# The first loads issued by ScalarE, and the first layer's node products placed ahead of the turn of the step tables, in a four-layer graph network

**Profiler page.** One profiled execution on the slowest core, in us unless ns is written; L12 is line 12 of the kernel. 1 busy time (PEld: TensorE's weight loads), 2 busy tenths in 40 slices (PEclk: granted clock), 3 DMA queues, 4 the chain that ended last, 5 costly groups with the idle time before them and its releaser, 6 DMA issues. The chain is left out here.

```text
span 2666.3 us, 33840 instructions
## 1 busy us (share of the span) xinstructions
PE 1774.1 (67%) x8170; PEld 1176.5 (44%) x8171; DVE 1437.3 (54%) x2776; ACT 1097.3 (41%) x2880; POOL 1460.0 (55%) x1110
## 2 busy tenths in 40 slices
PE   1788878857588488888888882879744444444440
PEld 0666656522234366666666661534422222222220
DVE  4698767601113499999999996750322222222224
ACT  0344444400003378778788772100233333333330
POOL 3466744300002888878888775000047777777775
PEclk9799999977799699999999996699865555555555
DMA  3354454696574699999999997047044444444442
GB/s 85 107 206 168 160 144 167 264 404 249 245 308 160 155 249 254 241 246 250 252 253 250 245 246 199 13 174 288 31 121 107 106 105 108 107 106 105 106 108 70
DMA packets 418065, 477.41 MB, mean 179 GB/s; under 512 B 100082, under 2 KB 364406, under 8 KB 412818
## 3 DMA queue, kind: packets, MB, share of 16 engines
q1 hardware_dynamic: 335793, 407.27, 50.0%
q0 software_dynamic: 82144, 68.71, 12.0%
HBM read 313.55 MB, written 161.10 MB: 178 GB/s over the span
## 5 line engine op out<-in xcount | busy, mean ns | idle before, releaser
L348 POOL DMA_INDIRECT big<-rel_table,relT x425 | 514.3, 1210 | 427.8 <-SPq L623 298.4
L348 POOL DMA_INDIRECT big<-u_table,srcT x425 | 574.0, 1351 | 138.6 <-issue 122.2
L1413 DVE TENSOR_TENSOR_SCAN big<-big,PS 128x375 f32<-128x375 bf16 (+1 forms) x170 | 147.0, 865 | 517.3 <-PE PS L785 517.3
L785 PE MATMUL PS<-ident,big 125*128 125x125 f32 x425 | 182.9, 469 | 358.9 <-ACT big L985 358.3
L724 PE MATMUL PS<-big,xT 125*128 125x250 f32 x1488 | 359.5, 390 | 72.1 <-ACT PS L1130 44.5
L724 PEld LDWEIGHTS PS<-big,xT 125*128 125x128 f32 x1488 | 272.2, 192 | 159.1 <-issue 133.0
L319 POOL TENSOR_TENSOR xT<-xT,tmp 125x1024 f32<-125x1024 f32 x93 | 176.2, 1895 | 202.0 <-DVE xT L1496 201.8
L785 PEld LDWEIGHTS PS<-ident,big 125*128 125x128 f32 x425 | 77.4, 182 | 466.1 <-ACT big L985 439.8
L985 ACT ACTIVATE big<-big,weightT 125x128 f32<-125x128 f32 x425 | 159.8, 397 | 230.6 <-DMA big<-rel_table,relT 230.1
L749 PE MATMUL PS<-big,x 125*32 125x500 f32 (+3 forms) x700 | 190.9, 613 | 51.6 <-DMA big<-adj 36.9
L1126 ACT ACTIVATE big<-PS 128x250 f32<-128x250 f32 x316 | 119.9, 379 | 222.7 <-PE PS L724 217.7
(11 more groups left out here) (254 smaller groups left out, 3616.3 us busy)
## 6 DMA issues: line engine op xcount, KB each, us to landing
big<-adj SPq DMA_DIRECT2D x40, 3125.0 KB, 17.0
adj<-big SPq DMA_DIRECT2D x79, 500.0 KB, 2.7
sums<-big SPq DMA_DIRECT2D x85, 336.0 KB
spread_v<-zeros SPq DMA_DIRECT2D x85, 312.5 KB
own_all<-in_dst SPq DMA_DIRECT2D x85, 312.5 KB
big<-in_edge_attr SPq DMA_DIRECT2D x85, 280.0 KB
big<-spread_v SPq DMA_DIRECT2D x85, 280.0 KB
sums<-big SPq DMA_DIRECT2D x85, 280.0 KB
```

The source lines that it names most:

```text
L348: return eng.indirect_dma_start(out=dst_ap, out_offset=None, in_=tab, in_offset=bass.IndirectOffsetOnAxis(ap=index, axis=0))
L785: nc.tensor.transpose(bank(part, d, P, (i - a) * P), rows[:, par * GRP + i, 0:d], ident[0:P, 0:P]).then_inc(sem("rows_turned"), 1)
L1413: V.tensor_tensor_scan(run_s[0:d, a * P:b * P], keep[0:d, a * P:b * P], bank(part, d, (b - a) * P), before, ALU.mult, ALU.add).then_inc(se ...
```

**Timings so far.**

| | before |
|---|---|
| median of 3 runs | 2649.39 us |
| lowest and highest | 2648.05 and 2664.39 us |
| profiled execution | 2668.09 us |
| its span | 2666.3 us |
| TensorE matmul, busy | 1774.1 us (67%) |
| VectorE, busy | 1437.3 us (54%) |
| ScalarE, busy | 1097.3 us (41%) |
| GpSimd, busy | 1460.0 us (55%) |
| mean granted TensorE clock | 0.796 of full speed |

**Task.**

```python
def _gcn_conv(x, row, col, norm, W, b, n_nodes):
    h = x @ W
    msg = h[row] * norm[:, None]
    out = jax.ops.segment_sum(msg, col, num_segments=n_nodes)
    return out + b
...
row, col, norm = _gcn_norm(edge_index, edge_attr, n)
h = jax.nn.elu(_gcn_conv(x, row, col, norm, W1, b1, n))       # 128 -> 32
h = jax.nn.elu(_gcn_conv(h, row, col, norm, W2, b2, n))       # 32 -> 64
return _gcn_conv(h, row, col, norm, W3, b3, n)                # 64 -> 128
...
x = _layernorm(x + _L0_gnn_ref(x, edge_index, edge_weight, ...))
x = _layernorm(x + _L1_gnn_ref(x, edge_attr_128, src, dst, ...))   # edge attention and an MLP
x = _layernorm(x + _L2_gnn_ref(x, src, dst, edge_weight, ...))     # one convolution, batch norm
x = _layernorm(x + _L3_gnn_ref(x, L3_gnn_weight, edge_weight, src, dst, edge_type_3))
```

**Patch.** ScalarE issues the loads of x, of the 29 weights and rows and of `start_dst`, ahead of its first copies; SyncE no longer does. TensorE makes the first layer's node products as soon as x, the lists, `block_row` and the weights are there, waits until VectorE has taken all seven groups, and turns the step tables after that. VectorE takes the products and copies `fold` first and copies the turned tables after that; the two counts of `prepared` become one.

```diff
-            "degree_ready", "step_keys_ready", "step_tables_copied",
-            "step_tables"))}
+            "degree_ready", "step_keys_ready", "step_tables"))}
...
 # SyncE
-            eng.dma_start(x[:, :, :], tiles(t["x"])).then_inc(sem("x_landed"), 16)
-            eng.dma_start(start_dst[:, :], t["dst"].rearrange("(j r p) -> r j p", j=GRP, p=P)[:, :, 0]).then_inc(sem("start_dst_landed"), 16)
-
-            wl = sem("weights_landed")
-            loads = [(w1[:, :], t["L0_gnn_W1"])]
...
-            assert len(loads) == WEIGHT_LOADS
-            for dst_ap, src_ap in loads:
-                eng.dma_start(dst_ap, src_ap).then_inc(wl, 16)
             eng.wait_ge(sem("prepared"), PREPARED["rows_int_ready"])
...
 # TensorE
             pe.wait_ge(sem("weights_landed"), 16 * WEIGHT_LOADS)
+            node_stage(x, D, "x_landed", 0, w1[:, :], D1, LOT)
+            pe.wait_ge(sem("products_taken"), NL)
             turn_steps()
-            pe.wait_ge(sem("prepared"), PREPARED["step_tables_copied"])
-            node_stage(x, D, "x_landed", 0, w1[:, :], D1, LOT)
             add_blocks()
...
 # ScalarE
+            act.dma_start(x[:, :, :], tiles(t["x"])).then_inc(sem("x_landed"), 16)
+            wl = sem("weights_landed")
+            loads = [(w1[:, :], t["L0_gnn_W1"])]
...
+            for dst_ap, src_ap in loads:
+                act.dma_start(dst_ap, src_ap).then_inc(wl, 16)
+            act.dma_start(start_dst[:, :], t["dst"].rearrange("(j r p) -> r j p", j=GRP, p=P)[:, :, 0]).then_inc(sem("start_dst_landed"), 16)
 
             copy_all_channels(D)
...
 # VectorE
             done(V.tensor_tensor(key_q, key_q, b250[:, :, None].to_broadcast([QS, 6, P]), ALU.subtract))
             dve.sem_inc(sem("prepared"), 1)
-            dve.wait_ge(sem("steps_turned"), 3)
-            for target, near, far, at in ((key_s, 0, 1, 0), (w_s, 2, 1, 2 * QS), (hi_s, 3, 4, 0)):
-                V.tensor_copy(target[:, 0:4 * QS], bank(near, P, 4 * QS))
-                done(V.tensor_copy(target[:, 4 * QS:STEPS], bank(far, P, 2 * QS, at)))
-            dve.sem_inc(sem("prepared"), 1)
...
             products(D1, lambda a, m, ps: V.tensor_copy(own[:, a:a + m, 0:D1], ps))
             for q in range(0, 128, D1):
                 done(V.tensor_copy(fold[q:q + D1, :], ident[q:q + D1, q:q + D1]))
+            dve.wait_ge(sem("steps_turned"), 3)
+            for target, near, far, at in ((key_s, 0, 1, 0), (w_s, 2, 1, 2 * QS), (hi_s, 3, 4, 0)):
+                V.tensor_copy(target[:, 0:4 * QS], bank(near, P, 4 * QS))
+                done(V.tensor_copy(target[:, 4 * QS:STEPS], bank(far, P, 2 * QS, at)))
             dve.sem_inc(sem("prepared"), 1)
```

More of the change, by code:

```diff
@@ L1103, in norm_turn_take @@
                             count["groups"] += 1
+            act.dma_start(x[:, :, :], tiles(t["x"])).then_inc(sem("x_landed"), 16)
+            wl = sem("weights_landed")
+            loads = [(w1[:, :], t["L0_gnn_W1"])]
+            loads += [(w2[q:q + D1, :], t["L0_gnn_W2"]) for q in range(0, 128, D1)]
+            loads += [(w3[q:q + D2, :], t["L0_gnn_W3"]) for q in range(0, 128, D2)]
+            for c, n in enumerate(("w1", "w2", "w4", "w6")):
+                loads.append((att_w[:, c, :], t["L1_gnn_" + n]))
+            loads += [(w_e3[:, :], t["L1_gnn_w3"]), (w_e5[:, :], t["L1_gnn_w5"]), (mlp1[:, :], t["L1_gnn_mlp_w1"]),
+                      (mlp2[:, :, :], t["L1_gnn_mlp_w2"].rearrange("(c p) d -> p c d", p=128)),
+                      (mlp_b1[:, :], t["L1_gnn_mlp_b1"].rearrange("(c p) -> p c", p=128)),
+                      (w_l2[:, :], t["L2_gnn_W"]),
+                      (rel_w[:, :, :], t["L3_gnn_weight"].rearrange("r i o -> i r o"))]
+            for c, n in enumerate(("b", "gamma", "beta")):
+                loads.append((l2_cols[:, c:c + 1], t["L2_gnn_" + n].rearrange("(p a) -> p a", a=1)))
+            for c, n in enumerate(("a1", "a2")):
+                loads.append((l2_cols[:, 3 + c:4 + c], t["L2_gnn_" + n].rearrange("(a n) -> a n", a=1).to_broadcast([D, 1])))
+            for n, r in row_of.items():
+                loads.append((r[:, :], t[n].rearrange("(a n) -> a n", a=1).to_broadcast([P, t[n].shape[0]])))
+            assert len(loads) == WEIGHT_LOADS
+            for dst_ap, src_ap in loads:
+                act.dma_start(dst_ap, src_ap).then_inc(wl, 16)
+            act.dma_start(start_dst[:, :], t["dst"].rearrange("(j r p) -> r j p", j=GRP, p=P)[:, :, 0]).then_inc(sem("start_dst_landed"), 16)
             copy_all_channels(D)
```

**Forecast.** The prediction took one load-queue chain to bound the build's start: 67 to 69 in place of 94.67 us, gaining 25 to 28, less 2 or 3 for sharing and lost overlap, gives 24 us and 2625 us, range 2616 to 2641.

**Outcome.** The edit saved 0.69% of the run time.

| | before | with the change |
|---|---|---|
| median | 2655.02 us (18 runs) | 2637.57 us (18 runs) |
| lowest and highest | 2645.69 and 2670.94 us | 2627.38 and 2650.77 us |
| ratio to before | | 0.9931, 95% interval 0.9914 to 0.9948 |
| span of the profiled execution | 2666.3 us | 2628.1 us |
| TensorE matmul, busy | 1774.1 us | 1763.0 us |

The change made the kernel 0.69% faster, 18.3 us of 2655.02, with an interval of 13.8 to 22.8 us (0.52% to 0.86%). It took no work away: VectorE and ScalarE are busy as long as before.

What follows compares the result with a forecast made beforehand.

Steps and rivals of the forecast that it cites:

- a single chain through SyncE's queue: Ahead of the adjacency build: one load queue delays VectorE's small transfers, so VectorE idles 23.12 us up to 58.65.
- the lead is carried to the build's end: After the build's start: everything later follows in order, so what the start loses should come off the end.
- the keys are made beside the products: Ahead of the build: VectorE's keys are ready near 51 us, beside node products that start from 43 or 45.
- the cost of sharing: At the start: x shares DMA engines with edge lists and indirect loads; with lost overlap, some 2 or 3 us off.
- The landing of the weights: ScalarE's loads at the start: issuing starts near 3 us and ends near 40; landed by some 42 to 45.
- The keys were to be ready near 51 us: VectorE's keys ahead of the build: without the 23.12 us wait, bound by the last indirect load, issued at 41.98.
- The way named for the other side: At the start: early x holds back last-row and edge-list loads by 19 us or more; build no earlier, about 2655 us.

**Why the prediction was right, and which of its sizes was off.**

The main cause of the outcome is that the build of the adjacency starts 21.1 us earlier, at 73.5 in place of 94.7 us, and takes as long as before (425.7 and 425.6 us). Two thirds of this come from the order: with only the node products placed ahead of the turns, and every load left on SyncE, the build started 14.0 us earlier, because TensorE then makes the products while VectorE waits and works out its keys, and 16.7 us of products go out of the chain. One third comes from the loads: with only the loads given to ScalarE it started 7.3 us earlier. The measured time agrees: 18.3 us less, interval 13.8 to 22.8.

Point by point:

- That a single chain through SyncE's queue sets the start of the build, and that the lead is carried to the build's end, was right. VectorE's wait of 23.1 us for the small transfers behind the weights is gone.
- That the keys are made beside the products, so that only products, turns and copies stand between the landed loads and the build, was right: these were to take 24 us (16.7 of products, 7.4 of turns and copies), and the build started 22.7 us after the first product.
- The step that was mis-sized is the cost of sharing: x and the weights were to be landed by 42 to 45 us, the products to begin then, and 2 to 3 us were taken off the gain, in the main for the transfers that x now meets. The products began at 50.8 us, 6 to 8 us later. They did not wait for the weights but for VectorE's block rows, a wait that the sum did not have. The block rows moved from 35.5 to 50.5 us: the first operand came at 8.8 in place of 4.45 us, and VectorE waited 3.2 and 7.8 us for the edge lists and the blocks. With ScalarE's loads held until these had landed, the block rows came at 35.5 us again, so the early loads of x and the weights were the cause. The gain is 21 us in place of 24.
- The landing of the weights was set too early as well, though that is hidden behind the block rows. With only the order changed the last of them was issued by 50.3 us and TensorE got it at 56.6, 6.4 us later; in the change the last was issued by 41.7 us, which makes some 48 us by an estimate from that distance.
- The keys were to be ready near 51 us, bound by the last indirect load. They came at 62.5 us, at the end of VectorE's own late chain; with ScalarE's loads held they did come at 51.0. This cost little, since the last products were taken only at 66.6 us.
- The way named for the other side, x holding back the last row and the edge lists, did happen, by 4.4 us at the last row and 15 at the block rows where 19 and more were feared. It took away more than half of what freeing the queue brings: the keys came 8.0 us earlier than before (62.5 in place of 70.5 us), where with ScalarE's loads held they came 19.5 us earlier. But it would not have left the build where it was, as was said of it: with only the order changed the keys came at 70.7 us, as before, and the build still started 14.0 us earlier.
- The measured 2637.6 us lies in the range of 2616 to 2641, near its slow end, and 12.6 us above the 2625 named. Of these 5.6 lie in the kernel before, whose median over 18 runs is 2655.0 where the first three gave 2649.4; the rest is the smaller gain.

What the two queues move together shows the sharing. These rows are busy times by engine from 5 to 13 us, then the granted clock, the share of the DMA engines and GB/s. Before, only SyncE's lists move in that stretch:

```profile
5.00:13.00 8.00, 3.15 (x4) 1.13 (x4) 4.42 (x13) 0.00 (x0) 0.00 (x0) 1.00 0.37 98
```

With the change x moves beside them; the second row is a later stretch, in which weights move:

```profile
5.00:13.00 8.00, 2.24 (x3) 1.13 (x4) 1.70 (x4) 0.00 (x0) 0.00 (x0) 1.00 0.37 97
...
33.00:36.00 3.00, 0.00 (x0) 0.00 (x0) 0.00 (x0) 0.00 (x0) 2.39 (x3) 1.00 0.97 172
```

Two engines that issue loads moved 97 GB/s where one moved 98, so x did not come on top of the lists but in their place; VectorE's busy time in that stretch fell from 4.4 to 1.7 us. The Trainium skill, page "DMA: Bandwidth & Descriptors", section "Issuing engines are not separate DMA queues", says that loads started by several engines run on the same 16 DMA engines and interleave, and that issuing from more than one saves only the time of the issuing. The trace agrees in that the second issuer added no throughput.

What holds the rate is open. The DMA engines were busy only 0.37 of the time with these loads, about six of 16 by an estimate from that share, where the weights brought them to 0.97 and 172 GB/s; x lies on 125 partitions and the lists on 85 and 125, most weights on 128, but whether that is the reason was not tried. The delay stands already in the issuing: SyncE had issued the last load of lists and blocks by 12.9 us before and by 26.6 with the change. Whether the issuing of the two engines got in each other's way, or only waited for the transfers, no run separates.

**What to carry to other kernels.**

When loads are moved to a second issuing engine, ask which transfers will be in flight together and which of them the chain needs first: here the first operands came 4 to 15 us later, and more than half of the gain that the freed queue brought to the keys went there. To hold the second engine's loads back until the first had landed was no cure: the weights then came last, and the build started 8.9 us later than with the loads issued at once. Work that another engine does between two waits of the critical engine is best placed so that it runs beside those waits; this order alone was worth twice as much as the moved loads. Where a gain lies at the start, read it off the trace at the first instruction of the next stage: there it is known to a tenth of a microsecond, while the whole time scatters by more than the gain.

**What the runs showed of the hardware that was not expected.**

The DMA issue that follows a large transfer carries its wait: the load of `start_dst`, 1.7 KB, took 18.95 us to issue behind x before the change, and in the changed kernel, where it comes last, it took 2.86 us; the stall had passed to the loads of W behind x, 26.67 us.

The profiled executions differ by 38.2 us, not by 21. The one of the kernel before is among its slower ones (2668.1 us, median 2655.0), the one of the changed kernel among its faster ones (2629.9 us, median 2637.6). The rest lies behind the build: 5.1 us between its end and the attention's first gather, and 11.6 us in one later stage. These rows are GpSimd's gathers of the attention and of the last layer, when the first and the last ran; before:

```profile
L348 POOL DMA_INDIRECT big<-u_table,srcT x425: 1206/1222/1926, 891.6 to 1602.1; - x142
L348 POOL DMA_INDIRECT big<-rel_table,relT x425: 1205/1210/1222, 1962.0 to 2604.4; - x142
```

With the change:

```profile
L347 POOL DMA_INDIRECT big<-u_table,srcT x425: 1208/1224/1887, 865.4 to 1574.8; - x142
L347 POOL DMA_INDIRECT big<-rel_table,relT x425: 1208/1212/1223, 1923.1 to 2566.1; - x142
```

Between the attention's last gather and the last layer's first lie 359.9 us before and 348.3 us with the change, in a stage that is the same in both. It took 359.9 us with only the loads given to ScalarE, 359.8 with only the order changed, and 345.6 with the whole change and ScalarE's loads held until the lists had landed. So it was long in three executions and short in the two that have the whole change; one trace of each kernel can't tell whether that is chance. If every run with the change had it 11.6 us shorter, the gain would be some 33 us, and the measured interval of 13.8 to 22.8 us has no room for that. In the executions where the stage is short, TensorE's granted clock is higher in its second part. The rows have busy times by engine, then the clock, the DMA share and GB/s, and show the 150 us that begin 48 us behind the last gather. Before:

```profile
1650.00:1700.00 50.00, 26.45 (x79) 18.06 (x80) 48.57 (x154) 4.96 (x11) 11.08 (x9) 0.53 0.18 39
1700.00:1800.00 100.00, 83.61 (x263) 45.31 (x263) 58.30 (x287) 11.48 (x32) 0.00 (x0) 0.85 0.31 126
```

With the change:

```profile
1622.70:1672.70 50.00, 26.47 (x95) 17.04 (x96) 48.45 (x157) 6.61 (x15) 10.79 (x9) 0.59 0.18 38
1672.70:1772.70 100.00, 84.34 (x274) 43.77 (x273) 58.59 (x284) 11.65 (x32) 0.00 (x0) 0.93 0.36 144
```

In the last 100 us the clock is 0.85 in the execution where the stage took 359.9 us and 0.93 in the one where it took 348.3. With only the order changed it was 0.83 there (359.8 us), with only the loads given to ScalarE 0.74 (359.9 us), with the loads held 0.93 (345.6 us). The 50 us before do not tell the two kinds apart: 0.53, 0.53 and 0.59 where the stage is long, 0.59 and 0.62 where it is short. These clocks are means of stretches in which it stands partly at its lower level of 1.2 GHz, half of full speed, and partly at 2.4. Why it is higher in some executions was not tried, nor whether it is the clock that shortens the stage. Single runs of one kernel here lie 19 to 33 us apart; how much of that is this stage is not shown.
